# Keys and queries projected right behind the scores; value, row and output chunks in two score banks; the gated layer's preparation reordered

### Which function is being tuned?

```python
# attention (L0, L3; L1 has 8 heads, its own norm and the diagonal in the mask)
q, k, v = heads(h @ Wq), heads(h @ Wk), heads(h @ Wv)
sim = where(adj, q @ k.T * scale, -big)
out = (softmax(sim) @ v) @ Wo + bo
# gated layer (L2)
Wh = einsum("bni,hoi->bhno", h, W) + bW
e = einsum("bhno,hop->bhnp", Wh, attn)
A = tanh(where(adj, e @ Wh.T, 0))
ha = concat(relu(A @ Wh)) @ A_w.T
hf = h @ fc_w.T
coeff = sigmoid(hf @ g1_w.T + ha @ g2_w.T + gbias)
out = hf * coeff + ha * (1 - coeff)
```

### What was edited?

In the attention layers the order of the chunks in a slot, of their numbers and of their reads is changed on TensorE, ScalarE and VectorE: k (even slots) and q (odd slots) come directly behind the scores, x0 behind step 1, v and x1 behind step 2. Keys and queries keep the bank `front_ps`; x0 goes to the first score bank, v and x1 to the last, with waits on the reads of the scores there, and the scores wait for the reads of those chunks. In the gated layer the first rows are loaded and normalised inside the block that prepares weights, the attention weights are loaded first, and the high and low parts of the mix and small weights are made last in that block. The declarations that only move are left out of the diff.

```diff
--- before.py
+++ after.py
@@ -136,11 +136,10 @@
             x = "y", j // PAIRS - 1
         elif batch_due(j, H_AHEAD) is not None:
             x = "h", batch_due(j, H_AHEAD)
-        if x:
-            at["x0"] = (*x, 0)
         if exists(j + 2):
             at["q"] = ("q", j + 2, 0)
         if x:
+            at["x0"] = (*x, 0)
             at["x1"] = (*x, 1)
         return at
 
@@ -155,15 +154,26 @@
 
         return sum(c[0] != "y" for c in CHUNKS[:NUMBER[chunk] + 1])
 
+    FRONT, SCORES_FIRST, SCORES_LAST = 0, 4, 5
+
     def bank_of(chunk):
 
         n = NUMBER[chunk]
-        return n % 4 if n < len(BEFORE) else 0
+        kind, _, part = chunk
+        if n < len(BEFORE):
+            return n % 4
+        return FRONT if kind in "kq" else SCORES_LAST if kind == "v" or part else SCORES_FIRST
 
     def bank_before(chunk):
 
         earlier = [n for n in range(NUMBER[chunk]) if bank_of(CHUNKS[n]) == bank_of(chunk)]
         return earlier[-1] + 1 if earlier else 0
+
+    def bank_read(number, j, a):
+
+        here = [c for i in range(j + 1) for name, c in slot_chunks(i).items()
+                if bank_of(c) == number and (i, int(name not in "kv")) < (j, a)]
+        return through(*here[-1]) if here else 0
 
     with ExitStack() as ctx:
         def sb(name, shape, dt):
@@ -252,7 +262,7 @@
         oT_lo = sem("oT_lo")
 
         def bank(chunk):
-            return (front_ps[:], pT_ps[:, 0], pT_ps[:, 1], oT_ps[:])[bank_of(chunk)]
+            return (front_ps[:], pT_ps[:, 0], pT_ps[:, 1], oT_ps[:], scores_ps[:, 0], scores_ps[:, 3])[bank_of(chunk)]
 
         def tiles_of(j, group):
 
@@ -534,19 +544,19 @@
                         copy_output(h - 2)
                     next_exps(0)
                     next_exps(1)
-                    chunk("x0", 1)
+                    chunk("k", 0)
+                    chunk("q", 1)
                     pT_first(h, 0)
-                    chunk("k", 0)
                     next_exps(2)
                     pT_first(h, 1)
-                    chunk("q", 1)
+                    chunk("x0", 1)
                     next_exps(3)
                     pT_first(h, 2)
                     chunk("v", 0)
+                    chunk("x1", 1)
                     if a == 1 and exists(j - 1):
                         output_hi(j - 1)
                     pT_first(h, 3)
-                    chunk("x1", 1)
 
                 make_hi(act)
                 if own_norm:
@@ -791,21 +801,26 @@
 
                 FRONTS = {"h": front_hT, "k": front_qk, "q": front_qk, "v": front_v, "y": front_y}
 
-                def front(chunk):
-
+                def front(chunk, j=-1, a=0):
+
+                    if bank_of(chunk) in (SCORES_FIRST, SCORES_LAST):
+
+                        last = 4 * (2 * min(j + 1, PAIRS_ALL - 1) + (a if exists(j + 1) else 1))
+                        pe.wait_ge(masked, last + (1 if bank_of(chunk) == SCORES_FIRST else 4))
                     if bank_before(chunk):
                         pe.wait_ge(front_read, bank_before(chunk))
                     FRONTS[chunk[0]](chunk).then_inc(front_done, 1)
 
                 def scores(j, group):
 
-                    if group == 0:
-                        pe.wait_ge(front_read, through("q", j, 0))
+                    read = through("q", j, 0)
                     first = 4 * (2 * j + group)
                     for m in range(2):
                         if first > 0:
 
                             pe.wait_ge(masked, first - 1 + m)
+                        read = max(read, bank_read((SCORES_FIRST, SCORES_LAST)[m], j - 1, group))
+                        pe.wait_ge(front_read, read)
                         q = 2 * group + m
                         for n, (i, l) in enumerate(PASSES):
                             for a in range(2):
@@ -858,21 +873,20 @@
 
                     def chunk(name, half):
                         if a == half and name in at:
-                            front(at[name])
+                            front(at[name], j, a)
 
                     if exists(j + 1):
                         scores(j + 1, a)
-                    chunk("x0", 1)
+                    chunk("k", 0)
+                    chunk("q", 1)
                     for t in range(RT):
                         times_values(h - 1, t)
                         transpose(h, t)
-                        if t == 0:
-                            chunk("k", 0)
                         if t == 1:
-                            chunk("q", 1)
+                            chunk("x0", 1)
                         if t == 2:
                             chunk("v", 0)
-                    chunk("x1", 1)
+                            chunk("x1", 1)
 
                 pe.wait_ge(ident_made, 2)
                 for chunk in BEFORE[0:2]:
...
+            stage_w, make_w_hi, make_w_lo = split_weights(nc, [
+                ([(w_stage[:].rearrange("p (t n) -> p t n", t=CT), w_cols.rearrange("(t p) n -> p t n", p=P))],
+                 w_stage[:], *(w[:].rearrange("p t n -> p (t n)") for w in w_sb)),
+            ], (staged_in[0:1], weights_hi, weights_lo))
+            stage_rest, make_rest_hi, make_rest_lo = split_weights(nc, [
+                ([(mix_stage[:].rearrange("p (t n) -> p t n", t=HEADS * CT), mix.rearrange("(t p) n -> p t n", p=P))],
+                 mix_stage[:], *(w[:].rearrange("p t n -> p (t n)") for w in mix_sb)),
+                ([(small_stage[:].rearrange("p (a t n) -> p a t n", a=3, t=CT)[:, a], w.rearrange("(t p) n -> p t n", p=P))
+                  for a, w in enumerate(small)],
+                 small_stage[:], *(w[:].rearrange("p a t n -> p (a t n)") for w in small_sb)),
+            ], (staged_in[1:3], rest_hi, rest_lo))
+
             with nc.Block() as block:
                 @block.sync
                 def _(sync):
                     with nc.allow_non_contiguous_dma(reason="columns of biases"):
+                        sync.dma_start(attn_sb[:], attn_t.rearrange("(t p) h o -> p t h o", p=P)).then_inc(rows_in, 16)
                         for t in range(CT):
                             sync.dma_start(wb[:, t, :, 0:DIM], w_rows[t * P:(t + 1) * P]).then_inc(rows_in, 16)
                             sync.dma_start(wb[:, t, :, DIM], b_heads[:, t * P:(t + 1) * P].rearrange("h p -> p h")).then_inc(rows_in, 16)
-                        sync.dma_start(attn_sb[:], attn_t.rearrange("(t p) h o -> p t h o", p=P)).then_inc(rows_in, 16)
+                        sync.dma_start(x_sb[:, 0], x_src[0]).then_inc(x_loaded[0], 16)
+                        stage_w(sync)
+                        sync.dma_start(wh_bias[:], b_heads.rearrange("h o -> (h o)").rearrange("(a n) -> a n", a=1).to_broadcast([P, HEADS * DIM])).then_inc(biases_in, 16)
                         sync.dma_start(gate_bias_sb[:], gate_bias.rearrange("(t p) -> p t", p=P)).then_inc(biases_in, 16)
-                    sync.dma_start(wh_bias[:], b_heads.rearrange("h o -> (h o)").rearrange("(a n) -> a n", a=1).to_broadcast([P, HEADS * DIM])).then_inc(biases_in, 16)
-
-                stage, make_hi, make_lo = split_weights(nc, [
-                    ([(w_stage[:].rearrange("p (t n) -> p t n", t=CT), w_cols.rearrange("(t p) n -> p t n", p=P))],
-                     w_stage[:], *(w[:].rearrange("p t n -> p (t n)") for w in w_sb)),
-                    ([(mix_stage[:].rearrange("p (t n) -> p t n", t=HEADS * CT), mix.rearrange("(t p) n -> p t n", p=P))],
-                     mix_stage[:], *(w[:].rearrange("p t n -> p (t n)") for w in mix_sb)),
-                    ([(small_stage[:].rearrange("p (a t n) -> p a t n", a=3, t=CT)[:, a], w.rearrange("(t p) n -> p t n", p=P))
-                      for a, w in enumerate(small)],
-                     small_stage[:], *(w[:].rearrange("p a t n -> p (a t n)") for w in small_sb)),
-                ], (staged_in, weights_hi, weights_lo))
-                block.sync(stage)
-                block.scalar(make_hi)
-                block.vector(make_lo)
+                    sync.dma_start(adj_sb[:, 0], adj_src[0]).then_inc(adj_loaded[0], 16)
+                    stage_rest(sync)
+                    sync.dma_start(res[:, 0], x_src[0]).then_inc(res_loaded[0], 16)
+                    for b in range(1, PER_LOOP):
+                        sync.dma_start(x_sb[:, b], x_src[b]).then_inc(x_loaded[b], 16)
+                        sync.dma_start(adj_sb[:, b], adj_src[b]).then_inc(adj_loaded[b], 16)
+                        sync.dma_start(res[:, b], x_src[b]).then_inc(res_loaded[b], 16)
+
                 identity_matrix(nc, block, ident[:], ident_made)
 
                 @block.gpsimd
                 def _(pool):
                     nc.gpsimd.memset(ones[:], 1.0).then_inc(ones_made, 1)
                     nc.gpsimd.memset(minus_half[:], -0.5).then_inc(ones_made, 1)
+                    pool.wait_ge(mean_var_done, 1)
+                    nc.gpsimd.tensor_scalar(var_eps[:], mean_var[:, :, 1], EPS, 1.0, ALU.add, ALU.mult).then_inc(var_eps_done, 1)
```

(69 more changed lines are left out.)

### Where does the old version spend its time?

One profiled execution on the slowest core, in us unless ns is written; L12 is line 12 of the kernel. 1 busy time (PEld: TensorE's weight loads), 2 busy tenths in 40 slices (PEclk: granted clock), 3 DMA queues, 4 the chain that ended last, 5 costly groups with the idle time before them and its releaser, 6 DMA issues. The chain is left out here.

```text
span 3965.4 us, 61382 instructions
## 1 busy us (share of the span) xinstructions
PE 3678.5 (93%) x21540; PEld 3007.5 (76%) x21540; DVE 2549.6 (64%) x5812; ACT 2585.8 (65%) x5267; POOL 2242.3 (57%) x2321
## 2 busy tenths in 40 slices
PE   7999995999999999995999999999999996999998
PEld 5777774777777777774888888888888885777776
DVE  7888874777777777773444444444444443788886
ACT  6888884888888888882444444444444442788886
POOL 6777765777776776751333333334333333777774
PEclk9999997999999999997999999999999998999999
DMA  2111112000001001002000000000000001111110
GB/s 63 57 57 46 49 33 73 22 25 23 30 25 33 20 25 33 12 17 88 9 19 20 19 19 19 20 19 30 27 20 19 19 11 56 36 44 51 57 49 33
DMA packets 143243, 131.38 MB, mean 33 GB/s; under 512 B 6256, under 2 KB 141552, under 8 KB 142960
## 3 DMA queue, kind: packets, MB, share of 16 engines
q1 hardware_dynamic: 142960, 127.56, 10.1%
HBM read 93.99 MB, written 33.55 MB: 32 GB/s over the span
## 5 line engine op out<-in xcount | busy, mean ns | idle before, releaser
L656 DVE TENSOR_TENSOR L_pT<-L_pT_ps,L_pT 128x512 fp32r<-128x512 f32 x1024 | 705.1, 689 | 312.5 <-ACT L_pT L519 312.5
L404 POOL TENSOR_SCALAR L_probs<-L_probs,L_row_recip 128x512 f32<-128x512 f32 x1024 | 699.4, 697 | 249.8 <-DVE L_row_recip L650 245.5
L510 ACT ACTIVATE L_probs<-L_probs,L_row_shift 128x512 f32<-128x512 f32 x1024 | 733.3, 717 | 146.8 <-DVE L_row_shift L641 131.3
L1236 POOL TENSOR_TENSOR L_a<-L_a_full,L_a 128x512 fp32r<-128x512 f32 x256 | 335.8, 1312 | 816.1 <-ACT L_a_full L1286 815.9
L850 PE MATMUL L_oT_ps<-L_pT,L_v_sb 128*128 128x512 f32 x2048 | 697.4, 422 | 75.2 <-ACT L_oT_part L495 67.5
L519 ACT ACTIVATE L_pT<-L_pT_ps 128x512 fp32r<-128x512 f32 x1024 | 607.9, 594 | 116.3 <-PE L_pT_ps L833 112.3
L641 DVE CUSTOM_DVE_ANT_0 L_probs<-L_scores_ps,L_mask 128x512 f32<-128x512 f32 x1024 | 647.2, 685 | 3.0 <-PE L_scores_ps L814 2.9
L833 PEld LDWEIGHTS L_pT_ps<-L_ident,L_probs 128*128 128x128 f32 x4096 | 505.6, 140 | 179.2 <-DVE L_pT L656 38.3
L833 PE MATMUL L_pT_ps<-L_ident,L_probs 128*128 128x128 f32 x4096 | 616.2, 273 | 23.7 <-DVE L_pT L656 13.8
L1284 ACT ACTIVATE L_a<-L_a_full 128x512 fp32r<-128x512 f32 x256 | 161.9, 632 | 665.5 <-DVE L_a_full L1400 665.3
L850 PEld LDWEIGHTS L_oT_ps<-L_pT,L_v_sb 128*128 128x128 f32 x2048 | 328.3, 190 | 165.2 <-ACT L_oT_part L495 111.6
(11 more groups left out here) (143 smaller groups left out, 5930.3 us busy)
## 6 DMA issues: line engine op xcount, KB each, us to landing
L_x_sb<-x SPq DMA_DIRECT2D x64, 512.0 KB, 4.1
L_res<-x SPq DMA_DIRECT2D x64, 512.0 KB, 3.9
x<-L_res SPq DMA_DIRECT2D x48, 512.0 KB, 2.9
L_adj_sb<-adj SPq DMA_DIRECT2D x48, 256.0 KB, 5.0
out<-L_res SPq DMA_DIRECT2D x16, 512.0 KB, 3.0
L_adj_sb<-adj_t SPq DMA_DIRECT2D x16, 256.0 KB, 4.4
L_probs<-L_qkv SPq DMA_DIRECT2D x2, 768.0 KB, 6.8
L_probs<-L_qkv SPq DMA_DIRECT2D x1, 1536.0 KB, 8.7
```

What stands on the lines that cost most here:

```text
L404: nc.gpsimd.tensor_scalar(part, part, row_recip[:, h % 4, q:q + 1], 1.0, ALU.mult, ALU.mult,).then_inc(probs_ready, 1)
L510: nc.scalar.activation(part, part, ACT.Exp, bias=row_shift[:, h % 4, q:q + 1], scale=-1.0, accum_out=row_sum[:, h % 4, q:q + 1],).then_inc ...
L656: nc.vector.tensor_tensor(pT[LO][:, t], pT_ps[:, t % 2], exact(pT[HI][:, t]), ALU.subtract).then_inc(pT_lo, 1)
L1236: nc.gpsimd.tensor_tensor(a_sb[LO][:, t], a_full[:, t], exact(a_sb[HI][:, t]), ALU.subtract).then_inc(tanh_lo, 1)
```

### How long did it take before?

| | |
|---|---|
| time, median of 3 runs | 3965.68 us (3965.41 to 3967.11) |
| the profiled execution's own time | 3967.17 us |
| its span | 3965.4 us |
| TensorE busy | 3678.5 us, 93% |
| VectorE / ScalarE / GpSimd busy | 2549.6 / 2585.8 / 2242.3 us |
| TensorE busy from 30 to 670 us (layer 0) | 563.24 of 640 us, granted clock 0.96 |
| from 720 to 1800 us (layer 1) | 1006.09 of 1080 us, granted clock 1.00 |
| from 1900 to 3250 us (layer 2) | 1349.08 of 1350 us, granted clock 1.00 |
| from 3330 to 3940 us (layer 3) | 549.56 of 610 us, granted clock 0.97 |

### Did it help?

Run time went down by 0.56%.

The changed kernel takes 3944.76 us (median of 4 runs, 3940.97 to 3946.52) against 3966.39 us (3965.41 to 3967.76) of the kernel before on the same chip: ratio 0.9944, 95% interval 0.9927 to 0.9961. That is 21.6 us less; 69 were forecast. The time lies at the very edge of the stated range, the direction was right, the size three times too large.

The account below looks back on a forecast made before the run. TensorE was taken to set the time in the attention layers, so its idle time was the price. Sum: 3965.7 - 110 (waits removed) + 60 (transposes) - 5 (gated layer) - 14 (shorter waits) = 3897 us, range 3845 to 3945.

Parts of the forecast that it names:

- Waits removed: Attention slots: TensorE's waits for the previous head's accumulator (67.5 us) and behind row chunks (24.9, 17.6) go; together 110 us gained.
- short ones: TensorE's shorter waits that go along with the long ones removed; 14 us gained, an estimate.
- Third transpose: Attention slots: waits for its alternating bank return 60 us: 26 even slots, 24 empty odd, 10 with short row chunk.
- The score banks themselves should be read in time: Attention slots: chunks placed in score banks are read before the scores need them; no cost entered in the sum.
- Gated layer: Weight preparation: the 9.6 us wait for first normalised rows shrinks, remainders now last cost 4.8 us; about 5 us gained.

### Why was the prediction right in direction and three times too large?

- **Main cause.** TensorE was freed of some 126 us of waits in the attention layers, but their steady state became only 17.0 us shorter: some 109 us were given back, where 60 had been forecast. The part that was not forecast is above all 50 us of new waits inside the scores, which came because TensorE then ran ahead of ScalarE. From the end of a head's first transpose on, ScalarE works through a fixed order without a gap: copy, exponential, copy, row chunk, exponential, copy, row chunk, about 3.9 us before the second row chunk is read. In the slots with transposed rows, where TensorE has little to do, this sequence sets the pace. Shown: with two copies of that sequence shortened from 512 to 64 columns the kernel took 3892.9 us for the changed kernel's 3944.8 and the pair of slots with transposed rows 16.29 us for 16.99, with VectorE's work untouched. With 0.59 us a slot taken from ScalarE ahead of that sequence the pair stayed at 17.00 us (that kernel took 3919.9 us, won almost wholly where layers end and begin). In layers 0 and 3 some 0.2 us of each of these waits is VectorE's order, which puts the third transpose's remainder before the chunk's (in layer 1 the chunk's remainder begins 0.04 us after its copy); no run tried that alone.
- **Waits removed: right.** The forecast was that the 67.5 us wait for the accumulator and the 24.9 and 17.6 us behind row chunks go, 110 us and some 14 us of short ones. By the distances between the starts of products, each less the shortest of its kind, the step from the scores to the first product with the values was 73 us too long in sum and the one into a projection 53 us, 126 us together. Both went; what is left of the waits for the accumulator, 17.3 us, stands at the layers' ends.
- **Third transpose: the mechanism right, the size too large.** 60 us were to be given back by the round of the two transpose banks, since 1.2 us of TensorE's own work stand against a copy and a remainder of 1.29 us. By the same distances it was 42 us: the third transposes stood 57 us over the shortest distance, but 15 us of that had been there before. The parts of the forecast did not come alike: 28 us for 26 in the even slots, 11 for 24 in the odd slots without a row or output chunk, 3 for 10 in those with a row chunk. The round takes 2.02 us where TensorE needs 1.82. With the value chunk put between the second and the third transpose the kernel took 3907.2 us, 37.6 us less. That the key and query remainder stands ahead of the transpose's counted for little: with the key and query chunks read behind the first transpose instead, the wait shrank by 0.15 us at most and the kernel took 3984.9 us, since ScalarE's copy had stood in a gap in which it could do nothing else.
- **"The score banks themselves should be read in time": the step that failed.** This term was put at nothing. The second half of the scores waited 0.7 us in 28 slots of layers 0 and 3, 1.0 us in 15 of layer 1 and 0.6 us in 14 others of layer 1, behind a value chunk; with what follows directly, 50 us. That is about the whole of the 47 us between the gain forecast and the gain measured, since the other errors nearly cancel: 18 us too much for the third transpose and 7 us too little for the gated layer stand against 8.5 us lost at starts and ends and some 17 us in the attention layers whose place was not found. Of the 50 us, the waits behind a value chunk, some 10 us, are not explained by ScalarE's sequence: they stayed at 0.6 us when it was shortened, and went when the value chunk was made one step earlier. But the bank is not at fault. With the values and the second row chunk out of the score banks the waits there were 0, the kernel took 3940.2 us for 3944.8, and the wait stood at the third transpose: behind transposed rows it started 1.54 us behind its product with the values for 0.75, and over all slots third transposes came 46 us later in sum. I had added up waits of one engine as if each could be dropped by itself, and not set ScalarE's order of work, from the moment at which its input exists, against TensorE's new pace. ScalarE's busy share would not have told me: 92% over the pairs with transposed rows in layer 0 of the changed kernel and 84% with the 0.59 us a slot left out at the head, at the same 17.0 us.
- **Ends of the layers: not thought of.** In the last slots there are no keys and queries left to stand ahead of the first product with the values, and the output chunk that stood there now comes later. TensorE's last three waits for the accumulator in layer 0 are 1.88, 1.90 and 1.77 us; before they were 1.88, 0.49 and 0.45. From the last scores of layer 0 to the first of layer 1 it takes 4.4 us more, from those of layer 3 to the end 2.9. Timeline of TensorE at the end of layer 0, the last two of these waits, before and then changed:

```profile
588.61 0.73 PE L850 MATMUL L_oT_ps<-L_pT,L_v_sb 128*128 128x512 f32 x2 [0.49 <-ACT L_oT_part L495]
...
594.62 2.13 PE L850 MATMUL L_oT_ps<-L_pT,L_v_sb 128*128 128x512 f32 x8 [0.45 <-ACT L_oT_part L495]
```

```profile
586.81 0.80 PE L865 MATMUL L_oT_ps<-L_pT,L_v_sb 128*128 128x512 f32 x2 [1.90 <-ACT L_oT_part L505]
...
596.83 2.13 PE L865 MATMUL L_oT_ps<-L_pT,L_v_sb 128*128 128x512 f32 x8 [1.77 <-ACT L_oT_part L505]
```

  That this reordering is what the ends lose by is read from the traces; it was not tried alone. From the last scores of layer 0 to the first of layer 1 it took 75.5 us before and 76.1 with the gated layer's part alone, but 75.5 to 79.9 in the runs with the new order and nothing left out, so how much the order costs there stays open. A part of it is the granted clock, 0.74 from 578.5 to 585 us in the changed kernel and 1.00 in the like stretch before.
- **Gated layer: mechanism right, size too small.** 5 us were forecast, the wait for the first rows less the remainders now made last: it fell from 9.6 to 4.5 us. What TensorE waits for there now is the end of those remainders, 3.95 us on VectorE (4.8 forecast). With the gated layer's part alone the kernel took 3955.45 us against 3965.57. From the last output of layer 1 to the gated layer's first slot it went from 80.4 to 68.6 us: the second group of weight products starts 9.8 us behind the first instead of 13.6, since VectorE copies the first results at once and no longer behind three remainders, and that group and the vectors behind it take 12.3 for 15.1 us. The windows of the stretch of these products, before and then changed (start and end, length, busy us of PE, PEld, DVE, ACT, POOL, granted clock, DMA share, GB/s):

```profile
1839.20:1867.90 28.70, 25.10 (x100) 21.22 (x100) 13.01 (x28) 8.47 (x12) 0.00 (x0) 0.74 0.30 106
```

```profile
1830.90:1853.10 22.20, 22.09 (x100) 19.44 (x100) 12.06 (x39) 8.24 (x12) 1.24 (x2) 0.81 0.77 252
```

  The same 100 products without the gap were granted more clock, 0.81 for 0.74.
- **The sum.** Spans: 17.0 us won in the steady state of the attention layers, 12.8 between layer 1 and the gated layer, 8.5 lost at starts and ends, and 0.6 lost in the rest: 20.7 us by these rounded terms, 20.6 between the profiles.

The Trainium skill (PSUM — Partial Sum Buffer, "PSUM bank collisions raise a hardware error") says that two engines must not touch a bank at the same time, readers included. By that, the copy and the remainder of one bank can't overlap, and the trace agrees: a transpose's remainder begins 0.03 us after the 0.60 us copy ends. It could not tell the rule from the program, though, since the remainder also reads what the copy writes. Either way a bank is held for the sum of both, plus the time that the copy waits in ScalarE's order.

### What carries over to other kernels?

Before a wait of the bounding engine is counted as gain, lay the other engines' ordered work of that slot beside its new pace, beginning where their input first exists: in the steady state here, work ahead of that point was free, and work behind it was not. A wait that moves when its bank is changed, with the distance between slots unchanged, names a place and not a cause. And where two banks are used in turn, compare the full round (write, copy, remainder, handing over) with the bounding engine's own work in between, and put filler work there.

### What did the runs show of the hardware that was not expected?

- 0.6 us of ScalarE work cost nothing at one place of its order and about its full length at another: 151 us of copies left out at the head of the slots came back as 159 us of waiting for masks, while the key or query copy, moved from ahead of the first transpose's copy to behind it, lengthened the odd empty slots of layer 1 by 0.61 us in the mean.
- In the gated layer TensorE was granted half its clock (1.2 of 2.4 GHz) for a short stretch, with no more than 0.2 us of idle time in the 4 us before it. What the engine had done right before were 16 products of 4 columns. Windows and timeline of the changed kernel:

```profile
1918.00:1922.00 4.00, 3.80 (x26) 3.15 (x24) 3.14 (x5) 1.80 (x5) 2.10 (x2) 0.99 0.00 0
1922.00:1925.40 3.40, 3.40 (x9) 2.70 (x9) 0.17 (x1) 1.70 (x3) 1.27 (x1) 0.51 0.00 0
1925.40:1930.00 4.60, 4.60 (x21) 3.75 (x20) 2.11 (x3) 0.81 (x2) 0.00 (x0) 1.00 0.00 0
```

```profile
1920.13 1.92 PE L1512 MATMUL L_front_ps<-L_s_weights,L_hT_full 128*128 128x4 f32 x16 [0.20 <-DVE L_hT L1387]
1921.91 4.60 PE L1486 MATMUL L_front_ps<-L_hT,L_gw 128*128 128x512 f32 x12
```

  The 12 products took 4.60 us, where the like 12 took 2.96 us elsewhere. There are two such stretches in the changed kernel, at 1922 and 2195 us, and none in the gated layer's slots before; with 1.6 us each they account for the 3.2 us by which these slots were longer, with nothing in them changed. The kernel with the gated layer's part alone has one. What decides when they come stays open.
